# Decoder of two layers on eight cores: norms of the two MoE layers by tile, another order in cross attention, and other clock-keeping matmuls

**Profiler page.** How to read it: one execution, slowest core, us unless ns; L and a number is a source line. 1 busy time by engine, 2 the same in 40 slices (tenths; PEclk the granted TensorE clock), 3 DMA queues, 4 the chain that set the end, 5 groups by cost and what they waited for, 6 DMA issues and landing times.

```text
span 171.6 us, 3359 instructions; the slowest of 8 cores (170.3 to 171.6 us)
## 1 busy us (share of the span) xinstructions
PE 157.1 (92%) x1187; PEld 111.1 (65%) x1187; DVE 108.1 (63%) x297; ACT 100.5 (59%) x244; POOL 80.8 (47%) x162
## 2 busy tenths in 40 slices
PE   6996997999998999989999989999978899999991
PEld 2582775877664656649999566545444446799991
DVE  2565677766615587458965755599877433676674
ACT  2465696666833448376985554777577742664430
POOL 2307329986995539516920302368864600052240
PEclk9999999999999999999999999999999999999999
DMA  5389999459100000000000150000000000000001
GB/s 128 87 132 313 321 306 310 172 167 347 61 4 0 0 0 0 4 0 0 0 4 4 32 227 4 0 0 0 0 4 0 0 4 0 0 4 2 0 0 31
DMA packets 3427, 11.44 MB, mean 67 GB/s; under 512 B 370, under 2 KB 1651, under 8 KB 2644
## 3 DMA queue, kind: packets, MB, share of 16 engines
q1 hardware_dynamic: 3412, 11.24, 21.5%
HBM read 11.11 MB, written 0.13 MB: 65 GB/s over the span
## 4 chain that ended last, share of the span: by engine, by line
PE 67%; DMA 11%; ACT 7%; DVE 6%; issue 3%; SPq 3%; POOL 2%; DVEq 0%; ACTq 0%
PE PS L250 62%; DMA c_w<-in_w 8%; DMA a_wqk<-in_wqk 3%; PE PS L613 2%; ACT b_probs L1206 2%; ACT a_probs L1122 2%; DVE pack_start L1609 1%; PE PS L553 1%; POOL a_probs L453 1%; ACT e_probsT L1343 1%; PE PS L761 1%; DVE e_max L1791 1%; ACT e_hidden L1349 1%; SPq L370 0%; POOL c_w_low L432 0%
## 5 line engine op out<-in xcount | busy, mean ns | idle before, releaser
L250 PE MATMUL PS<-ones_for_clock 128*128 128x512 bf16 x86 | 24.3, 411 | 1.3 <-POOL ones_for_clock L437 1.3
L1791 DVE TENSOR_REDUCE e_max<-PS 128x2 f32<-128x1024 f32 x16 | 19.0, 1222 | 2.4 <-PE PS L250 2.1
L1343 ACT ACTIVATE e_probsT<-PS 128x512 f32<-128x512 f32 x32 | 17.1, 597 | 5.1 <-PE PS L250 5.1
L414 POOL TENSOR_TENSOR rstd<-bn_mean_var,minus_half 128x2 f32<-128x2 f32 (+1 forms) x6 | 4.5, 755 | 32.9 <-DVE bn_mean_var L1369 32.1
L1122 ACT ACTIVATE a_probs<-PS,a_negmax 128x256 f32<-128x256 f32 x32 | 14.8, 475 | 7.8 <-DVE a_negmax L1429 7.8
L1609 DVE SCALAR_TENSOR_TENSOR pack_start<-PS,router,pack_start 128x128 f32<-128x128 f32 x50 | 14.3, 345 | 4.9 <-PE PS L250 4.7
L453 POOL TENSOR_SCALAR a_probs<-a_probs,a_recip 128x256 f32<-128x256 f32 x32 | 14.9, 481 | 5.2 <-DVE a_recip L1441 5.2
L250 PEld LDWEIGHTS PS<-ones_for_clock 128*128 128x128 bf16 x86 | 8.4, 104 | 13.0 <-issue 6.3
L538 POOL TENSOR_TENSOR hidden<-silu,up 128x256 f32<-128x256 f32 x9 | 6.6, 735 | 14.3 <-ACT silu L1259 14.3
L1259 ACT ACTIVATE silu<-PS 128x512 f32<-128x512 f32 (+1 forms) x17 | 9.9, 581 | 4.3 <-PE PS L250 4.3
L432 POOL TENSOR_TENSOR c_w_low<-c_w,c_w_high 128x256 fp32r<-128x256 f32 x16 | 11.6, 727 | 1.3
(11 more groups left out here) (255 smaller groups left out, 426.7 us busy)
## 6 DMA issues: line engine op xcount, KB each, us to landing
c_w<-in_w SPq DMA_DIRECT2D x2, 1024.0 KB, 14.9
pack_fw<-in_fw SPq DMA_DIRECT2D x1, 1104.0 KB, 11.3
f_gate<-in_fg SPq DMA_DIRECT2D x1, 1088.0 KB, 12.8
f_up<-in_fu SPq DMA_DIRECT2D x1, 1088.0 KB, 5.8
pack_cw<-in_cw SPq DMA_DIRECT2D x1, 1028.0 KB, 17.9
pack_ew<-in_ew SPq DMA_DIRECT2D x1, 838.0 KB
pack_aw<-in_aw SPq DMA_DIRECT2D x1, 768.0 KB, 10.2
a_wv<-in_wv SPq DMA_DIRECT2D x2, 256.0 KB, 3.1
```

What stands on the lines that cost most here:

```text
L250: return mm_(o, l, r, start=first, stop=last)
L1343: A(PTE[k][:, 2 * j * N:(2 * j + 2) * N], pb(slot_bank("t", u)), ACT.Exp, scale=1.0 / math.sqrt(EY)).then_inc(S["e_exp"], 1)
L1791: V.tensor_reduce(ME[g % 2][:, i * JY:(i + 1) * JY].rearrange("p (h a) -> p h a", a=2)[:, :, a:a + 1], PS[:, w % 2 * 1024:(w % 2 + 1) * 10 ...
```

**Timings so far.**

- median of 3 runs: 173.47 us (173.01 to 174.26)
- the profiled execution: 173.62 us, span 171.6 us on core 5, the slowest
- spans of the cores: 170.3 to 171.6 us
- busy: PE 157.1 us (92%), DVE 108.1, ACT 100.5, POOL 80.8
- granted TensorE clock: 1.00 on core 5 (0.996 to 1.000 over the cores)
- TensorE busy, MoE c, 77 to 98 us: 21.00 of 21 us
- TensorE busy, cross attention e, 118 to 142 us: 21.45 of 24 us
- twelve clock-keeping matmuls from 1.35 us: 4.98 us
- nine clock-keeping matmuls from 144.79 us: 2.10 us

**Computes.**

```python
x = x + _L0_attn_ref(_layernorm(x), ...)                     # a: 16 heads of 64
x = x + _L0_xattn_ref(ctx_768, _layernorm(x), mask, ...)     # b: 2 heads of 64, keys from context and x
x = x + _L0_ffn_ref(_layernorm(x), ...)                      # c: MoE, 8 experts of 256, top 2
x = x + _L1_attn_ref(_layernorm(x), ...)                     # d: one head of 128
x = x + _L1_xattn_ref(_layernorm(x), ctx_768, ...)           # e: cross attention, 16 heads of 8, below
x = x + _L1_ffn_ref(_layernorm(x), ...)                      # f: MoE, 16 experts of 128, top 8, one shared

def _L1_xattn_ref(x, y, Wq, bq, Wk, bk, Wv, bv, W1, b1, W2, b2):
    q = (x @ Wq + bq).reshape(B, N, NUM_HEADS, HEAD_DIM)
    k = (y @ Wk + bk).reshape(B, M, NUM_HEADS, HEAD_DIM)
    v = (y @ Wv + bv).reshape(B, M, NUM_HEADS, HEAD_DIM)
    scores = jnp.einsum('bnhd,bmhd->bhnm', q, k) / np.sqrt(HEAD_DIM)
    attn = jax.nn.softmax(scores, axis=-1)
    out = jnp.einsum('bhnm,bmhd->bnhd', attn, v).reshape(B, N, IMAGE_DIM)
    return jax.nn.relu(out @ W1 + b1) @ W2 + b2
```

**Patch.** At the start ten clock-keeping matmuls stand ahead of the first turning in place of twelve, and two behind it in place of three. For the two MoE layers (c and f) each tile has its own variance, inverse root and semaphore count; ScalarE normalises tile 0 and VectorE tile 1, the other way round than before. Ahead of c the key projection `e_keys(2)` is in two halves, one behind the turning, three clock-keeping matmuls are gone, ScalarE's key copies stand elsewhere, and `SUM_BANKS` has two banks exchanged. In cross attention `negative_maxima` does both heads of a pair with one pair of operations, scores, turned scores and weighing come in another order, the last maxima have bank 2 of their own, and the last four exponentials each take one half of two heads' scores, so that `e_weigh(3, 2)` waits for two of them and not for all four. Four clock-keeping matmuls ahead of `e_weigh(3, 2)` make room for the matmuls of the bias, and the second projection of the hidden layer runs by halves of its input, the first behind the first ReLU. The wait values follow.

```diff
@@ -295,6 +295,13 @@
+        BY_TILE = ("c", "f")
+
+        def norms(layer, i=NT - 1):
+
+            before = LAYERS[:LAYERS.index(layer)]
+            return sum(NT if x in BY_TILE else 1 for x in before) + (i + 1 if layer in BY_TILE else 1)
+
         def keys(k, a=0, b=M, rows=slice(0, P)):
@@ -312,18 +319,20 @@
         SLOTS = [("m", 0)] + [("t", u) for u in range(4)] + [("m", 1)] + [("t", u) for u in range(4, 8)]
-        SLOTS += [("m", 2)] + [("t", u) for u in range(8, 14)] + [("m", 3)] + [("t", u) for u in range(14, 24)] + [("m", 4)]
-        LAST_BANKS = (0, 1, 2, 3, 4, 7, 5, 0)
+        SLOTS += [("m", 2)] + [("t", u) for u in range(8, 14)] + [("m", 3)] + [("t", u) for u in range(14, 24)]
+        LAST_BANKS = (0, 1, 3, 7, 4, 5, 2, 3)
...
                 return LAST_BANKS[n % (2 * JY)]
+            if (kind, n) == ("m", GY):
+                return 2
             return (4, 5, 7)[SLOTS.index((kind, n)) % 3]
...
-            order = SLOTS + [("t", u) for u in range(2 * JY * (GY - 1), 2 * JY * GY)]
+            order = SLOTS + [("m", GY)] + [("t", u) for u in range(2 * JY * (GY - 1), 2 * JY * GY)]
             at = order.index((kind, n))
@@ -358,7 +367,7 @@
         OUT_BANKS = (6, 0)
-        SUM_BANKS = (7, 3, 6, 2)
+        SUM_BANKS = (7, 6, 3, 2)
         KEY_BANKS = (5, 4, 6, 6)
@@ -482,16 +491,17 @@
-            inverse_roots(rs[:, 0:NT], mv3[:, 0:NT, 1], S["norm_var"], nth(LAYERS, "c"), S["norm_rstd"])
+            for i in range(NT):
+                inverse_roots(rs[:, i:i + 1], mv3[:, i, 1:2], S["norm_var"], norms("c", i), S["norm_rstd"])
             pool.wait_ge(S["c_lg"], 1)
...
-            inverse_roots(rs[:, 0:NT], mv3[:, 0:NT, 1], S["norm_var"], nth(LAYERS, "d"), S["norm_rstd"])
+            inverse_roots(rs[:, 0:NT], mv3[:, 0:NT, 1], S["norm_var"], norms("d"), S["norm_rstd"])
             plus_bias("d")
-            inverse_roots(rs[:, 0:NT], mv3[:, 0:NT, 1], S["norm_var"], nth(LAYERS, "e"), S["norm_rstd"])
+            inverse_roots(rs[:, 0:NT], mv3[:, 0:NT, 1], S["norm_var"], norms("e"), S["norm_rstd"])
             plus_bias("e")
@@ -506,15 +516,14 @@
                     pool.wait_ge(S["e_t"], 1)
-                heads = slice(0, 2) if only is None else slice(only, only + 1)
-                for a in range(heads.start, heads.stop):
-                    nm = NMX[g % 2][:, :].rearrange("p (m a c) -> p m a c", a=2, c=BY)[:, :, a, :]
-                    whole = ME[g % 2][:, :].rearrange("p (m a) -> p m a", a=2)[:, :, a:a + 1]
-                    po.did(nc.gpsimd.tensor_copy(nm[:, :, MX:MX + 1], whole))
-                    po.wait()
-                    last = nc.gpsimd.tensor_tensor(nm[:, :, MX + 1:MX + 2], whole, nm[:, :, MX:MX + 1].bitcast(f32),
-                                                   ALU.subtract)
-                last.then_inc(S["e_nm"], 1)
+                nm = NMX[g % 2][:, :].rearrange("p (n c) -> p n c", c=BY)
+                whole = ME[g % 2][:, :].rearrange("p (n o) -> p n o", o=1)
+                if only is not None:
+                    nm, whole = nm[:, only::2, :], whole[:, only::2, :]
+                po.did(nc.gpsimd.tensor_copy(nm[:, :, MX:MX + 1], whole))
+                po.wait()
+                nc.gpsimd.tensor_tensor(nm[:, :, MX + 1:MX + 2], whole, nm[:, :, MX:MX + 1].bitcast(f32),
+                                        ALU.subtract).then_inc(S["e_nm"], 1)
@@ -549,7 +559,8 @@
                 for i in range(NT):
-                    pe.wait_ge(*((S["norm_xn"], nth(LAYERS, layer)), (S["norm_act"], 2 * nth(LAYERS, layer)))[i])
+                    by_dve = i == (1 if layer in BY_TILE else 0)
+                    pe.wait_ge(*((S["norm_xn"], nth(LAYERS, layer)) if by_dve else (S["norm_act"], 2 * nth(LAYERS, layer))))
                     last = turn(pb(banks[i], i * P, (i + 1) * P), xn[:, i * D:(i + 1) * D], ident)
@@ -673,10 +684,10 @@
             pe.wait_ge(S["ones"], 1)
-            keep_clock(0, 12)
+            keep_clock(0, 10)
             pe.wait_ge(loaded["start"], 16)
             front("a", 7, 7)
-            keep_clock(0, 3)
+            keep_clock(0, 2)
             project(0)
@@ -869,8 +880,11 @@
-                keep_clock({"c": 2, "f": 6}[L], {"c": 1, "f": 9}[L])
+                if L == "f":
+                    keep_clock(6, 9)
                 front(L, 7, {"c": 7, "f": 5}[L])
+                if L == "c":
+                    e_keys(2, M // 2, M)
                 pe.wait_ge(S["experts_xh"], {"c": 1, "f": 3}[L])
@@ -881,15 +895,16 @@
-            def e_keys(g):
-                mm(pb(KEY_BANKS[g]), col("ew", "wk", g * P, (g + 1) * P, slice(0, DC + 1)),
-                   CTE[0:DC + 1, :]).then_inc(S["e_k"], 1)
+            def e_keys(g, a=0, b=M):
+                last = mm(pb(KEY_BANKS[g], a, b), col("ew", "wk", g * P, (g + 1) * P, slice(0, DC + 1)),
+                          CTE[0:DC + 1, a:b])
+                if b == M:
+                    last.then_inc(S["e_k"], 1)
...
             e_keys(1)
-            keep_clock(1, 2)
-            pe.wait_ge(S["norm_var"], nth(LAYERS, "c"))
-            e_keys(2)
+            pe.wait_ge(S["norm_var"], norms("c", 0))
+            e_keys(2, 0, M // 2)
@@ -996,7 +1011,8 @@
-                pe.wait_ge(S["e_exp"], 2 * JY * g + (JY * (mt // 2 + 1) if g else JY + 2 * (mt // 2 + 1)))
+                pe.wait_ge(S["e_exp"], 2 * JY * g + (JY + 2 * (mt // 2 + 1) if g == 0 else JY + 2 * (mt - 1)
+                                                     if g == GY - 1 and mt > 1 else JY * (mt // 2 + 1)))
                 if mt == 0 and g >= 1:
@@ -1038,51 +1054,51 @@
             e_scores(10)
             e_weigh(0, 2)
+            e_turned(1, 1)
             e_weigh(0, 3)
-            e_turned(1, 1)
             e_scores(11)
             e_turned(1, 2)
             e_scores(12)
             e_weigh(1, 0)
+            e_scores(13)
             e_maxima(3)
             e_turned(1, 3)
-            e_scores(13)
             e_weigh(1, 1)
             e_turned(2, 0)
             e_scores(14)
             e_weigh(1, 2)
+            e_turned(2, 1)
             e_weigh(1, 3)
-            e_turned(2, 1)
             e_scores(15)
             e_turned(2, 2)
             e_weigh(2, 0)
+            e_maxima(4)
+            e_weigh(2, 1)
             e_turned(2, 3)
-            e_weigh(2, 1)
-            e_maxima(4)
             e_turned(3, 0)
+            e_turned(3, 1)
             e_weigh(2, 2)
-            e_turned(3, 1)
             e_weigh(2, 3)
             e_turned(3, 2)
...
             e_weigh(3, 0)
             e_weigh(3, 1)
-            keep_clock(1, 4)
+            pe.wait_ge(S["bias_xb"], nth(BIASED, "e"))
+            for i in range(NT):
+                mm(pb(i, 0, D), ident, XB[:, i * D:(i + 1) * D], last=False)
             e_weigh(3, 2)
             e_weigh(3, 3)
...
             for k in range(2):
                 mm(pb(4 + k, 0, N), W1E[:, k * D:(k + 1) * D], OET[:, :]).then_inc(S["e_h"], 1)
-            pe.wait_ge(S["bias_xb"], nth(BIASED, "e"))
-            for i in range(NT):
-                mm(pb(i, 0, D), ident, XB[:, i * D:(i + 1) * D], last=False)
-            pe.wait_ge(S["e_hc"], 2)
-            for i in range(NT):
-                for k in range(2):
+            for k in range(2):
+                pe.wait_ge(S["e_hc"], k + 1)
+                for i in range(NT):
                     last = mm(pb(i, 0, D), H1E[:, k * N + i * P:k * N + (i + 1) * P],
                               col("ew", "w2", k * D, (k + 1) * D), first=False, last=k == 1)
-                last.then_inc(S["e_y"], 1)
+                    if k == 1:
+                        last.then_inc(S["e_y"], 1)
             pe.wait_ge(S["fg_split"], 3)
@@ -1097,12 +1113,13 @@
-                n, tile = nth(LAYERS, layer), xn[:, D:2 * D]
+                n, i = nth(LAYERS, layer), 0 if layer in BY_TILE else 1
+                tile = xn[:, i * D:(i + 1) * D]
                 act.wait_ge(S["norm_negmean"], n)
-                A(tile, pb(1, 0, D) if layer == "f" else xt(1), ACT.Identity, bias=negmean[:, 0:1]).then_inc(S["norm_act"], 1)
-                act.wait_ge(S["norm_rstd"], n)
+                A(tile, pb(i, 0, D) if layer == "f" else xt(i), ACT.Identity, bias=negmean[:, 0:1]).then_inc(S["norm_act"], 1)
+                act.wait_ge(S["norm_rstd"], norms(layer, i))
                 act.wait_ge(S["norm_act"], 2 * n - 1)
-                A(tile, tile, ACT.Copy, scale=rs[:, 1:2]).then_inc(S["norm_act"], 1)
+                A(tile, tile, ACT.Copy, scale=rs[:, i:i + 1]).then_inc(S["norm_act"], 1)
@@ -1230,12 +1247,13 @@
                 if L == "c":
-                    e_high_keys(1)
+                    e_high_keys(0)
                 act.wait_ge(S["norm_xt"], nth(LAYERS, L))
...
                 if L == "c":
+                    e_high_keys(1)
                     e_high_keys(2)
@@ -1330,7 +1347,7 @@
             for g in range(GY):
-                for n in range(2 * JY):
+                for n in range(2 * JY if g < GY - 1 else JY):
```

(50 more changed lines are left out.)

**Effect.** Faster: a run takes 1.1% less time than it did.

| | before | after |
|---|---|---|
| median of 5 runs | 173.50 us (173.01 to 174.93) | 171.91 us (171.56 to 172.25) |
| ratio, 95% interval | | 0.9887 (0.9845 to 0.9930) |
| spans of the cores | 170.3 to 171.6 us | 168.5 to 170.4 us |
| granted TensorE clock, mean over the span | 0.996 to 1.000 | 0.990 to 1.000 |

What follows compares the result with a forecast made beforehand. A weight load was taken to set the pace at the start, waits and TensorE's order later. Savings of 0.7 + 1.3 + 0.4 = 2.4 us, less a little for clock-keepers, gave 2.3 us, so 171.2 us, range 170.2 to 172.5.

Steps and rivals of the forecast that it cites:

- largest term: Cross attention: fewer GpSimd operations, earlier maxima and halved last weighing were to save together about 1.3 us.
- The first MoE's norm: Ahead of the first MoE: turning no longer behind a whole key projection and three clock-keepers, one tile normalised early; 0.7 us.
- Ahead of the last MoE: Half of 1.16 us of matmuls moves under the ReLU and the second turning waits for shorter work; 0.4 us.
- The start: Up to about 72 us: TensorE work starting 0.6 us earlier still waits for a weight transfer landing at 25.14 us; nothing counted.
- Cross attention: Cheaper negative maxima, half the wait for the last maxima and half the last weighing; together about 1.3 us.
- half a wait: In cross attention, earlier maxima and the new bank save perhaps half of the later exponentials' 1.02 us wait.
- The passes of negative maxima: In cross attention, two GpSimd operations in place of four: each pass gives back about 0.4 us.
- The halved weighing behind the last exponentials: End of cross attention: with the exponentials in the other order, only half of 1.07 us of weighing stays behind them.
- The strongest way to the other side: First MoE without fillers: TensorE falls to its lower clock, costing 5 us, about 176 us; slower was given 0.04.
- The price of a half clock: First MoE: early fillers at 0.42 us against 0.23 later; some 5 us of matmuls at half speed cost 5 us.

**Why the prediction was right in its sum and wrong in its largest term.**

**The outcome and its main cause.** The kernel went from 173.50 to 171.91 us, ratio 0.9887 (0.9845 to 0.9930), where 171.2 us was forecast. The main cause is the shorter path ahead of the first MoE: from the second output of layer b to the MoE's first product every core takes 4.09 us in place of 4.94. The second is the path ahead of the last MoE (second projection by halves, then the norm by tile), 5.15 in place of 5.54 us from the projection of the hidden layer to the first product. With the first MoE's norm alone the kernel took 175.42 us against 176.3 on its chip (ratio 0.9965, 0.9927 to 1.0003) and the stretch was 4.09 us; with the rest of the change and cross attention as before the ratio was 0.9867 (0.9804 to 0.9931), as good as with the whole change. These two make 1.24 us. The forecast lies 0.7 us from the measured time, inside its range of 170.2 to 172.5, though its largest term failed: that is luck in part.

**The first MoE's norm (forecast 0.7 us, measured 0.85): right.** The argument was that the tile was ready 0.7 us before TensorE came to turn it, being busy with a key projection and three clock-keepers, and that a tile normalised early shortens the rest. That is what the trace shows: from the last normalised tile to the first product 0.85 us in place of 1.51, and that tile ready 0.20 us earlier. The MoE behind it takes the same 21.2 to 21.4 us before and after, so the gain arrives unchanged at the next layer.

**Ahead of the last MoE (forecast 0.4 us, measured 0.39): right in size.** The forecast named two parts, half of the second projection moved under the ReLU and a second turning that waits for less. No run separates them. By the traces the second projection starts 0.43 us earlier (1.27 us behind the first one in place of 1.70), and 0.20 of the 0.39 us are there already when VectorE starts the norm's statistics, so about half of the gain would come from the halves and about half from the norm by tile; that split is read from the traces, not tested.

**The start (forecast nothing): right in what the traces show.** Ten clock-keepers in place of twelve bring the first turned tile to a copy at 6.30 us in place of 6.65 (medians of 48 and 16 cores), and layer b's first copy still starts at a median of 54.08 us against 54.03. The reason given, a weight transfer in the chain, holds on three of the eight cores of the kernel before, the slowest among them; on the five others the chain does not go through it, and why the earlier start gives nothing there stays open. The start was not timed alone.

**Cross attention (forecast 1.3 us, measured 0.07 us, and 1.1 us worse than before on three of the eight cores): wrong, and this is the step that failed.** From its first turning to the projection of the hidden layer it takes 35.13 to 35.17 us in place of 35.21 to 35.24. The forecast counted a saving in each pass of negative maxima (GpSimd's copy and subtraction of the row maxima), half a wait, and half of the last weighing, as if what comes earlier were used.

The failed part is the order. TensorE's program now has the last maxima ahead of the turned scores of the group before. It waits 1.03 us for GpSimd there, and ScalarE, which had its next exponentials 0.16 us after the last in the kernel before, stands idle for 2.13 us. The prediction saw the turned scores move behind the maxima and priced the place at half of a wait of 1.02 us saved; it should have asked what ScalarE does meanwhile. With that one call put back ahead of the maxima, and nothing else, ScalarE's pause shrank to 0.17 us and the stretch from the last maxima to the projection from 9.00 to 8.02 us on all cores. The ratio was then 0.9792 (0.9731 to 0.9853), and the time 172.85 us against 173.88 for a kernel on the same chip in the changed order with fillers in the wait, both at full clock there: that is 1.0 us for one moved line, and cross attention as a whole then takes 34.16 to 34.20 us, 1.03 us less than before of the forecast 1.3.

The passes of negative maxima were sized too large as well. GpSimd's pass did shrink by the forecast 0.4 us (0.89 to 0.49 us for the last one), but VectorE's maxima, which it needs, end 0.24 us later in the new order, so the last negative maxima are ready 0.17 us earlier. TensorE's maxima of the two passes before come only 0.10 and 0.13 us earlier, counted from the first turning. The forecast does not say how its 1.3 us add up: 0.51 for the half wait and 0.53 for the half weighing leave 0.26 us for all passes.

**The halved weighing behind the last exponentials (half of 1.07 us, part of the 1.3 us) gave 0.33 us.** From the end of the last exponential to the projection of the hidden layer it is 2.39 us in place of 2.72. The first half may start after two of the four exponentials, but the bias matmuls, 0.71 us, stand ahead of it in TensorE's order, so both weighings run as one block of 1.07 us. On core 2 it starts at 136.82, 0.24 us ahead of the end of the exponentials (134.93 + 2.13 = 137.06); in the kernel before it started 0.10 us behind that end. Timeline of the kernel after:

```profile
134.93 2.13 ACT L1371 ACTIVATE e_probsT<-PS 128x512 f32<-128x512 f32 x4
...
136.18 0.71 PE L250 MATMUL PS<-x_plus_bias,pack_start 128*128 128x128 f32 x4
136.82 1.07 PE L250 MATMUL PS<-e_probsT,e_values 128*32 128x256 f32 x16
```

**The strongest way to the other side** was a fall of TensorE's clock at the first MoE, where three clock-keeping matmuls (fillers) were taken out. It did not come: the granted clock is 1.00 there from 72 to 77 us in all eight traces. The price of a half clock had been read from the fillers at the start of the kernel before, 0.42 us each against 0.23 later, although the granted clock is given as 1.00 there, from 2 to 6 us; those rows alone do not show that the clock slowed them. The clock fell elsewhere, behind the new wait in cross attention, where no filler had been taken: to 1.2 GHz (a granted clock of 0.51 to 0.66 from 134 to 137 us, with 1.94 us for sixteen weighing matmuls that take 1.07 us at 2.4 GHz), on three of eight cores on each of two chips, and it cost 1.1 us on each. Four clock-keeping matmuls in the wait kept it at 2.4 GHz on all eight cores of two chips, and the stretch from the last maxima to the projection at 8.98 to 9.01 us. The Trainium skill ("TensorE: Matmul & The Clock Gate", Part 1) says that a monitor sets the clock by how busy the engine has lately been; the runs agree, since work in the wait took the fall away; why it strikes three cores of eight with the same program, no run here shows.

**Why the sum came out right all the same.** The stages of an undisturbed core give 0.85 + 0.07 + 0.39 = 1.31 us, where 2.3 us were forecast, and 1.59 us were measured (by the ratio's interval 0.7 to 1.55% of 173.5, so 1.2 to 2.7 us). Taken off 173.5 us, 1.31 us give 172.2 us, still inside the forecast's range: the range was wide enough to hold the loss of its largest term. In the two profiled executions the slowest cores differ by 1.22 us at the end: 0.85 and 0.39 from the paths ahead of the MoEs, 1.03 since the slowest core before came out of the first layer at 55.28 us and the slowest after at 54.25, and 1.05 lost again to the clock in cross attention. Nothing shows the 1.03 us to be the change's: the medians of that point over the cores are equal within 0.05 us, and a single core of the kernel after came out as late as 55.06 us on another chip. It is a late transfer: in the kernel before, the weights of the first MoE land at 25.14 us on the slowest core and at 23.74 and 23.81 us on the two others whose chain of waits goes through them, which come out at 53.97 and 54.02 us in place of 55.28. The time is that of the slowest of eight, and two losses of about 1 us, one in each kernel, nearly cancel. How much of the 1.59 us beyond 1.31 is chance, the runs do not settle.

**What to carry to other kernels.**

When an engine that works in order gets a wait moved earlier, look at what stood behind the wait and who lives on it: work for another engine belongs ahead of the wait, not behind. Price each saved operation only up to the next wait that it meets. And a gain of about 1% on eight cores needs the stages of each core, for one late transfer or one fall of the clock on one core is as large.

**What the runs showed of the hardware.**

- A wait of TensorE of 1.03 us was followed, some 2 us later, by a fall to 1.2 GHz on 6 of 16 cores, while the others kept 2.4 GHz in the same program; it cost 1.1 us. With four matmuls in the wait none of 16 cores fell, with a wait of 0.38 us none of 8.
- The granted clock was 1.00 in the first MoE on one chip (0.97 to 1.00 in the last) and as low as 0.81 for several us at a time on two others, in every kernel traced there. The kernel before took 176.3 and 177.4 us there against 173.5, 1.6 to 2.2% more. The ratio of the whole change was 0.989 on the first chip and 0.988 on the third all the same.
